# Sigmoid and root taken off VectorE, and a recurrence's steps placed two heads sooner, in a four-pass decoder kernel

## The chip, the cores and the metric

The kernel runs on all 8 cores of one Trainium2 chip. The batch of 16 sequences of 256 tokens is split two to a core, and the cores never exchange data. The metric is the device time of the slowest core, in microseconds (us). Before the change it is 297.28 us, the median of three runs (296.82 to 298.05).

## The reference

Six residual blocks on x of 128 channels: feed-forward, mixer attention, feed-forward, expert attention, gated linear attention, expert attention. The two last kinds matter here.

```python
# gated linear attention (16 heads of 8), once between the two expert attentions
gk = log_sigmoid(x @ Wg1 @ Wg2 + bg2) / 16
S  = exp(gk)[..., None] * S + k[..., None] * v[..., None, :]      # per token
o  = einsum('bhdv,bhd->bhv', S, q) * SCALE
o  = o * rsqrt(mean(o * o, axis=-1) + EPS) * g_norm_w             # the root
g  = x @ Wg
x  = x + (o * (g * sigmoid(g))) @ Wo                              # the sigmoid

# expert attention (8 heads of 64, 8 experts), run twice
sel    = argmax(sigmoid(x @ w_gate))                 # one expert a head and token
values = value_experts[sel](x);  attn = softmax(causal(q k))
x      = x + 0.5 * sum over heads of output_experts[sel](attn @ values) * gate
```

## The kernel before

A core keeps its two sequences in on-chip memory from start to end. Expert attention is made for one sequence at a time, so there are four **passes**, numbered 0 to 3: `r = 0, 1` are the first expert attention of sequences 0 and 1, `r = 2, 3` the second. Beside a pass, in the same engines' queues, runs other work that is independent of it: beside pass 0 the second sequence's mixer end and feed-forward, beside passes 1 and 2 the gated linear attention of sequence 0 and 1 (functions `gla_*`), beside pass 3 nothing. Behind its expert products each pass also issues the front of the pass after it (`moe_front_*`: layer norm, gate logits, queries, keys).

Each engine executes its instructions strictly in the order written. Where work beside a pass goes is written out by hand: a pass has **points** 0 (start), 1 to 8 (head h done, first half), 9 to 16 (probabilities of head h turned), 17 (attention products issued) and 18 to 33 (expert product g issued, 18 + g). Generators yield a point ahead of each step, and `beside.until(point)` runs the steps whose point has come. The tables `GLA_AT`, `END_AT`, `FFN_AT` and `FRONT_AT` hold these points for each engine. In pass 0 the points of `END_AT` and `FFN_AT` are counted from 100. On GpSimd the points only order its own list, which here is one list with nothing between.

A pass goes like this. First half: TensorE makes scores of head pairs (L1100, L1102) and 16 value products (`expert_values`, L1117 to L1119), two per point, into two banks in turn; VectorE takes the row maxima (`largest`, L1293) and the chosen expert's values (`select`, L1281), and TensorE's product j waits for selection j - 2. ScalarE exponentiates (L1214) and copies the turned probabilities (L1223). The reciprocal of the softmax sums (L1309) becomes a coefficient that TensorE turns (L1133), ScalarE copies (L1230), and the SyncE queue stores to memory (L1261) and loads back spread over partitions (L1266); `COEFS_AT[r]` is the head behind which this stands. Second half: attention products (`weigh`, L1156); VectorE scales their two halves by the loaded coefficients (L1318), makes 16 masked picks (L1326, three buffers, so pick g waits for expert product g - 3), and TensorE makes 16 expert products (`expert_outputs`, L1170). The last step adds the result to x (L1331).

The gated linear attention's chain: layer norm (L164 to L183; the root is a power on GpSimd, L174), turned norm (L198), low-rank, q and k products (L1376 to L1378), gate factor and value rows (L1381, L427), values split in a high part (ScalarE, L437) and a low part (VectorE, L444), values spread over rows in four chunks (L452), outer products and scans (L465, L476), states times queries on GpSimd (L485, two halves), their sums on TensorE (L495, two halves), rows turned (L1407), squares (L1454), mean (L1505, L1507), root (a guess by Ln and Exp on ScalarE, L207 and L208, refined on VectorE, L213 to L215), scaling (L1510), gate product (GpSimd, L1484), turned (L1412), copied (L1459), output product (L1417), residual (L1514). The gate's sigmoid is Exp on ScalarE (L1448), plus one on GpSimd (L1473), reciprocal on VectorE (L1502).

Of the kernel before, what the change touches and what calls it, by code (L numbers as in the profile page):

```python
# [456 lines left out]
def outer_and_scan(dve, s, v_bank, v_bias, n, chunk):  # L457
# [4 lines left out]
    for e in (2 * chunk, 2 * chunk + 1):  # L462
        v = v_bank[:, (e % 2) * T:(e % 2 + 1) * T]
        if v_bias is None:
            ins = dve.tensor_tensor(s.kv[:, e, :], v, s.kT[:, n, :], ALU.mult)  # L465
        else:
            ins = dve.scalar_tensor_tensor(s.kv[:, e, :], v, v_bias[:, e:e + 1], s.kT[:, n, :], ALU.add, ALU.mult)
        ins.then_inc(s.kv_done, 1)
# [870 lines left out]
def gla_stage(nc, k):  # L1339
# [15 lines left out]
    (s.low_psum, s.low_ready, s.gate_psum, s.gate_exp_ready, s.gate_ready, s.one_added, s.sigmoid_ready, s.o_sq_ready,
     s.z_ready, s.guess_ready, s.on_ready, s.gated_ready, s.on_turned, s.onT_ready, s.out_ready, s.x_done, s.oT_ready,
     s.o_rows, s.bg_ready) = s.sems(
        "low_psum", "low_ready", "gate_psum", "gate_exp_ready", "gate_ready", "one_added", "sigmoid_ready", "o_sq_ready",
        "z_ready", "guess_ready", "on_ready", "gated_ready", "on_turned", "onT_ready", "out_ready", "x_done", "oT_ready",
        "o_rows", "bg_ready")  # L1360
# [404 lines left out]
```

## Time and profile before

| | us |
|---|---|
| runs | 296.82, 297.28, 298.05 |
| profiled execution | 296.38 |
| its span, core 1 (the slowest) | 294.6 |
| spans of cores 0 to 7 | 290.0, 294.6, 291.5, 294.5, 290.8, 293.5, 293.0, 290.5 |
| busy on core 1: TensorE, VectorE | 262.6 (89%), 213.0 (72%) |
| busy on core 1: ScalarE, GpSimd | 124.7 (42%), 56.9 (19%) |

The span runs from the first to the last instruction of a core. In the rows below PE is TensorE, DVE VectorE, ACT ScalarE, POOL GpSimd, SPq SyncE's queue, and L170 is line 170 of the kernel. In a timeline the columns are start, duration, engine, line, operation, output and inputs with their shapes, count, and in brackets the idle time of that engine just before, with what ended it. A row with a count merges instructions that follow each other; a row's duration reaches to the end of the last of them, so neighbouring rows overlap by a few tenths.

### The profile page before, as it was taken

To read this page: it belongs to the slowest core of one execution; us is meant where nothing else is said; L and a number is where in the kernel's file an instruction comes from. 1 tells how busy PE (TensorE), PEld (TensorE's weight loads), DVE (VectorE), ACT (ScalarE), POOL (GpSimd) and SP (SyncE) were. 2 spreads that over 40 slices of the span, in tenths; PEclk is the share of its full clock that TensorE was granted. 3 is DMA by queue.
4 is the path that set the end of the run, shared out by engine and by line. 5 is a ranking of instruction groups with operands and counts; after the bars stand their busy time and mean duration, and the time that the engine had idled before them with its cause. 6 is when DMAs were issued, how large, how long until landed. Compare 5 with 4: busy or idle time off the path is not lost.

```text
span 294.6 us, 5158 instructions; the slowest of 8 cores (290.0 to 294.6 us)
## 1 busy us (share of the span) xinstructions
PE 262.6 (89%) x1933; PEld 198.7 (67%) x1933; DVE 213.0 (72%) x532; ACT 124.7 (42%) x356; POOL 56.9 (19%) x57
## 2 busy tenths in 40 slices
PE   8878799998799998789999788799987969999896
PEld 6556576447655566789767457796764759867696
DVE  2648978938396547575869987579698966797683
ACT  2154365832578971013378411215971104377000
POOL 5222005991100000120000441200035121000000
PEclk9999999999999999699999999999998999999999
DMA  7994000000009320000191200005702000066200
GB/s 170 321 334 174 0 2 0 3 0 2 0 4 200 88 75 0 2 0 2 22 238 33 72 2 2 0 0 129 164 5 72 0 0 2 23 163 140 57 2 18
DMA packets 7433, 18.57 MB, mean 63 GB/s; under 512 B 944, under 2 KB 4464, under 8 KB 7152
## 3 DMA queue, kind: packets, MB, share of 16 engines
q1 hardware_dynamic: 7408, 18.24, 23.7%
q8 instruction: 15, 0.25, 0.4%
q14 instruction: 10, 0.08, 0.1%
HBM read 17.81 MB, written 0.43 MB: 62 GB/s over the span
## 4 chain that ended last, share of the span: by engine, by line
PE 51%; DVE 27%; issue 7%; POOL 6%; ACT 5%; DMA 3%; POOLq 0%; SPq 0%; DVEq 0%; ACTq 0%
PE bank L1170 14%; DVE all_states L476 5%; PE bank L191 4%; PE bank L1117 4%; PE bank L809 3%; DVE mixer_vaug L1281 3%; PE bank L1119 3%; PE bank L1118 3%; DVE all_turned_place L1326 2%; PE bank L793 2%; DVE all_norm L183 2%; POOL all_rstd L174 2%; PE bank L1102 2%; PE bank L1100 2%; POOL all_prod L485 2%
## 5 line engine op out<-in xcount | busy, mean ns | idle before, releaser
L1281 DVE COPY_PREDICATED mixer_vaug<-moe_onehot,bank 128x512 f32<-128x512 uint32 x64 | 45.1, 728 | 15.9 <-PE bank L1119 15.7
L1170 PE MATMUL bank<-all_pack_moe_o,all_turned_place 128*128 128x128 f32 x352 | 46.8, 283 | 4.3 <-DVE all_turned_place L1326 4.0
L1170 PEld LDWEIGHTS bank<-all_pack_moe_o,all_turned_place 128*128 128x128 f32 x352 | 43.4, 197 | 6.3 <-issue 3.5
L191 PE MATMUL bank<-all_clock_rows 128*128 128x256 bf16 x275 | 38.5, 288 | 1.1 <-POOL all_clock_rows L239 1.1
L1326 DVE TENSOR_TENSOR all_turned_place<-moe_masks,mixer_probs 128x512 f32<-128x512 bf16 x44 | 30.7, 716 | 12.1 <-PE bank L1170 11.9
L1117 PE MATMUL bank<-all_experts_high,moe_n_high 128*128 128x512 f32 x64 | 30.7, 480 | 4.2 <-DVE mixer_vaug L1281 4.1
L191 PEld LDWEIGHTS bank<-all_clock_rows 128*128 128x128 bf16 x275 | 26.8, 103 | 9.6 <-issue 2.9
L1214 ACT ACTIVATE mixer_probs<-mixer_probs,moe_minus_max 128x128 f32<-128x128 f32 x64 | 28.3, 444 | 5.9 <-DVE moe_minus_max L1293 5.8
L476 DVE TENSOR_TENSOR_SCAN all_states<-all_decay,all_states 128x256 f32<-128x256 f32 x32 | 27.5, 899 | 0.0
L1223 ACT ACTIVATE all_turned_place<-bank,moe_top_gate 128x256 f32<-128x256 f32 x64 | 23.2, 418 | 10.0 <-PE bank L1143 9.8
L174 POOL TENSOR_TENSOR all_rstd<-all_var_eps,all_minus_half 128x2 f32<-128x2 f32 x12 | 8.8, 731 | 90.9 <-DVE all_var_eps L169 90.7
L1119 PE MATMUL bank<-all_experts_high,moe_n_low 128*128 128x512 f32 x64 | 25.5, 398 | 0.0
L1118 PE MATMUL bank<-all_low_moe_v,moe_n_high 128*128 128x512 f32 x64 | 25.2, 394 | 0.0
L1170 PE MATMUL bank<-all_pack_moe_o,moe_picked 128*128 128x128 f32 x160 | 22.5, 286 | 1.7 <-DVE moe_picked L1326 1.4
L1170 PEld LDWEIGHTS bank<-all_pack_moe_o,moe_picked 128*128 128x128 f32 x160 | 20.3, 199 | 2.6 <-DVE moe_picked L1326 2.6
L1117 PEld LDWEIGHTS bank<-all_experts_high,moe_n_high 128*128 128x128 f32 x64 | 12.0, 188 | 13.2 <-DVE mixer_vaug L1281 9.9
L485 POOL TENSOR_TENSOR all_prod<-all_states,all_qT 128x1024 f32<-128x1024 f32 x6 | 14.2, 2373 | 30.3 <-DVE all_states L476 30.3
L1293 DVE CUSTOM_DVE_ANT_0 mixer_probs<-bank,all_pack_moe_masks 128x128 f32<-128x128 f32 x64 | 19.0, 355 | 1.0 <-PE bank L1102 0.6
L1326 DVE TENSOR_TENSOR moe_picked<-moe_masks,mixer_probs 128x512 f32<-128x512 bf16 x20 | 15.0, 751 | 2.3 <-PE bank L1170 1.6
L1143 PE MATMUL bank<-all_pack_ffn,mixer_probs 128*128 128x128 f32 x96 | 16.2, 278 | 0.2
L1143 PEld LDWEIGHTS bank<-all_pack_ffn,mixer_probs 128*128 128x128 f32 x96 | 11.4, 140 | 5.7 <-ACT all_turned_place L1223 2.7
L1119 PEld LDWEIGHTS bank<-all_experts_high,moe_n_low 128*128 128x128 f32 x64 | 12.1, 189 | 2.8
(212 smaller groups left out, 440.4 us busy)
## 6 DMA issues: line engine op xcount, KB each, us to landing
moe_masks<-masks_out SPq DMA_DIRECT2D x32, 256.0 KB, 6.2
all_pack_moe_v<-in_moe_v SPq DMA_DIRECT2D x1, 2048.0 KB, 16.7
all_pack_moe_o<-in_moe_o SPq DMA_DIRECT2D x1, 2048.0 KB, 22.4
moe_coefs<-coefs_out SPq DMA_DIRECT2D x8, 256.0 KB, 4.1
all_pack_mix_back<-in_mix_back SPq DMA_DIRECT2D x1, 640.0 KB, 8.9
all_pack_moe_front<-in_moe_front SPq DMA_DIRECT2D x1, 608.0 KB, 11.2
all_pack_mix_front<-in_mix_front SPq DMA_DIRECT2D x1, 581.5 KB, 7.0
all_pack_gla<-in_gla SPq DMA_DIRECT2D x1, 520.5 KB, 22.9
```

The costliest lines, as they stand in the source:

```text
L191: pe.matmul(k.bank[bank][:, T:2 * T], k.clock_rows[:, 0:P], k.clock_rows[:], start=fresh, stop=True, skip_group_check=True)
L476: dve.tensor_tensor_scan(s.M[:, e, :], s.decay[:, n, :], s.kv[:, e, :], 0.0, ALU.mult, ALU.add).then_inc(s.scan_done, 1)
L485: eng.tensor_tensor(s.prod[:, e, :], s.M[:, e, :], s.qT[:, n, :].unsqueeze(1).broadcast_to([P, D // 2, T]), ALU.mult).then_inc(s.prod_read ...
L1117: pe.matmul(out, high, k.experts_high[:, e, :], start=True, stop=False)
L1118: pe.matmul(out, high, k.experts_low[:, e, :], start=False, stop=False)
L1119: pe.matmul(out, low, k.experts_high[:, e, :], start=False, stop=True).then_inc(s.experts_ready, 1)
L1143: ins = pe.transpose(s_banks[h % 2][:, b * P:(b + 1) * P], s.probs[:, h, b * P:(b + 1) * P], w["ident"])
L1170: ins = pe.matmul(acc[:, t * C:(t + 1) * C], s.picked[g % 3][:, j, t * P:(t + 1) * P], w["moe_o"][:, p, e + j, :], start=(g == 0 and j == ...
L1214: ins = act.activation(s.probs[:, h, at], s.probs[:, h, at], ACT.Exp, scale=-1.0, bias=s.minus_max[:, h, t:t + 1], accum_out=s.sums[:, t * ...
L1223: ins = act.activation(s.probsT[:, h, at], s_banks[h % 2][:, at], ACT.Copy, scale=s.top_gate[:, t * EH + h:t * EH + h + 1])
L1281: dve.copy_predicated(s.values[:, t, :, :], s.onehot[:, t, :, e:e + 1].bitcast(U32).broadcast_to([P, EH, EK]), e_banks[j % 2][:, :].rearra ...
L1326: dve.tensor_tensor(s.picked[g % 3], s.masks[:, p, e:e + 2, :], s.oT[:, p, :].unsqueeze(1).broadcast_to([P, 2, T]), ALU.mult).then_inc(s.p ...
```

## The change

On ScalarE, q and k are copied ahead of the gate factors and behind a wait of their own (`qk_psum`), and the sigmoid is made whole: Exp, Ln of one plus it, Exp of the negative. GpSimd drops the addition of one and gains the root, a power of 128x32 elements. VectorE drops the reciprocal and the refinement. The outer products of a chunk become one instruction. Steps of the recurrence move to earlier points, some to half points (`until(AT_HEAD + 2 * p - 0.5)`, between a pair's scores or maxima and its values); the second sum of the states moves from behind the attention products to ahead of them, the coefficients one head later in passes 1 and 2, the gate on ScalarE from point 12 to 17. The mixer's end and the feed-forward beside pass 0 move one or two points forward, and the next pass's front one expert product back on TensorE. GpSimd's `minus_half` grows to 32 columns.

```diff
-GLA_AT = {"tensor": (3, 5, 6, 7, 8, 9, 11, 12, 14, 17, 18, 22, 23), "scalar": (3, 3, 5, 6, 6, 7, 12, 20, 20, 27, 30),
-          "pool": (2, 8, 13, 13, 14, 14, 14), "vector": (0, 1, 6, 8, 10, 12, 13, 16, 20, 22, 24)}
+GLA_AT = {"tensor": (2.5, 4, 4.5, 6.5, 7, 8, 10, 11, 13, 16, 17, 22, 23), "scalar": (2, 3, 4, 4, 4, 5, 17, 17, 20, 27),
+          "pool": (0, 4, 12, 12, 17, 17, 20, 21), "vector": (0, 0.5, 4.5, 7, 8, 10, 12, 20, 21, 25)}
...
-END_AT = {"tensor": (115, 116, 117), "scalar": (116,), "vector": (115, 118)}
-FFN_AT = {"tensor": (120, 121), "scalar": (120,), "pool": (118, 119), "vector": (118, 119, 124)}
-FRONT_AT = {"tensor": (25, 26, 26, 27), "scalar": (31, 32, 32, 32), "pool": (20, 20), "vector": (25, 25, 30, 32, 33)}
+END_AT = {"tensor": (114, 115, 116), "scalar": (115,), "vector": (114, 116)}
+FFN_AT = {"tensor": (119, 120), "scalar": (119,), "pool": (116, 118), "vector": (116, 118, 123)}
+FRONT_AT = {"tensor": (26, 27, 27, 28), "scalar": (31, 32, 32, 32), "pool": (25, 25), "vector": (25, 26, 31, 32, 33)}
...
-COEFS_AT = (2, 2, 2, 1)
+COEFS_AT = (2, 3, 3, 1)
...
     # outer_and_scan, where v has no bias
+        dve.tensor_tensor(s.kv[:, 2 * chunk:2 * chunk + 2, :], v_bank[:, :].rearrange("p (e t) -> p e t", t=T),
+                          s.kT[:, n, :].unsqueeze(1).broadcast_to([P, 2, T]), ALU.mult).then_inc(s.kv_done, 2)
...
     # moe_tensor and moe_vector, ahead of a pair's values
+        beside.until(AT_HEAD + 2 * p - 0.5)
...
     # gla_scalar
+    act.wait_ge(s.qk_psum, n + 1)
+    act.activation(s.kT[:, n, :], v[:, T:2 * T], ACT.Copy)
+    act.activation(s.qT[:, n, :], v[:, 0:T], ACT.Copy).then_inc(s.qkT_ready, 1)
+    yield at[3]
     act.wait_ge(s.qkz_ready, n + 1)
...
-    act.activation(s.gate[:], x[:, 0:TILES * C], ACT.Copy)
-    act.activation(s.gate_exp[:], x[:, 0:TILES * C], ACT.Exp, scale=-1.0).then_inc(s.gate_exp_ready, 1)
+    chain.link(act.activation(s.gate_exp[:], x[:, 0:TILES * C], ACT.Exp, scale=-1.0))
+    act.activation(s.gate[:], x[:, 0:TILES * C], ACT.Copy).then_inc(s.gate_exp_ready, 1)
+    chain.link(act.activation(s.gate_exp[:], s.gate_exp[:], ACT.Ln, bias=1.0))
+    act.activation(s.gate_exp[:], s.gate_exp[:], ACT.Exp, scale=-1.0).then_inc(s.sigmoid_ready, 1)
...
-    root_guess(act, chain, s, s.ms, n)
...
     # gla_pool
-    pool.tensor_scalar(s.gate_exp[:], s.gate_exp[:], 1.0, None, ALU.add).then_inc(s.one_added, 1)
...
+    pool.wait_ge(s.z_ready, n + 1)
+    pool.tensor_tensor(s.rs[:], s.ms[:], k.minus_half[:], ALU.pow).then_inc(s.root_ready, 1)
...
     # gla_vector
-    dve.wait_ge(s.one_added, n + 1)
-    dve.reciprocal(s.gate_exp[:], s.gate_exp[:]).then_inc(s.sigmoid_ready, 1)
...
-    refine_root(dve, chain, s, s.ms, n)
+    dve.wait_ge(s.root_ready, n + 1)
```

## Rows read from the trace of the kernel before

**Rows 1.** Cores: span and mean granted clock, core 0.
```profile
core 0: 290.0 us, clock 0.994
```

**Rows 2.** Timeline, VectorE, updates of x: core 0, pass 0; core 1, passes 0 and 1.
```profile
138.11 0.42 DVE L1331 SCALAR_TENSOR_TENSOR all_x<-bank,all_x 128x256 f32<-128x256 f32 x1 [0.78 <-PE bank L1170]
...
141.85 0.42 DVE L1331 SCALAR_TENSOR_TENSOR all_x<-bank,all_x 128x256 f32<-128x256 f32 x1 [0.79 <-PE bank L1170]
...
197.75 0.42 DVE L1331 SCALAR_TENSOR_TENSOR all_x<-bank,all_x 128x256 f32<-128x256 f32 x1 [0.79 <-PE bank L1170]
```

**Rows 3.** Windows (stretch, length, busy PE PEld DVE ACT POOL, clock, DMA): cores 0, 1.
```profile
120.50:127.00 6.50, 5.90 (x52) 5.50 (x50) 4.83 (x14) 0.53 (x2) 0.70 (x1) 1.00 0.01 3
...
120.50:127.00 6.50, 6.48 (x32) 6.49 (x33) 2.97 (x5) 0.38 (x1) 0.00 (x0) 0.54 0.01 3
```

**Rows 4.** Timeline, TensorE, pass 0, expert products and the next front's norm.
```profile
117.98 1.16 PE L1170 MATMUL bank<-all_pack_moe_o,all_turned_place 128*128 128x128 f32 x8 [1.22 <-DVE all_turned_place L1326]
120.52 2.07 PE L1170 MATMUL bank<-all_pack_moe_o,moe_picked 128*128 128x128 f32 x8 [1.38 <-DVE moe_picked L1326]
...
130.16 0.42 PE L198 MATMUL bank<-all_pack_ffn,all_norm 128*128 128x128 f32 x2 [0.50 <-DVE all_norm L183]
```

**Rows 5.** Timeline, VectorE, pass 1, between the halves.
```profile
171.43 1.75 DVE L1502 RECIPROCAL mixer_qk<-mixer_qk 128x256 f32<-128x256 f32 x1 [0.90 <-POOL mixer_qk L1473]
173.10 0.63 DVE L1318 TENSOR_TENSOR mixer_probs<-bank,moe_coefs 128x512 f32<-128x512 f32 x1
```

**Rows 6.** Timeline, TensorE, pass 1, second half.
```profile
170.58 2.39 PE L1156 MATMUL bank<-all_turned_place,mixer_vaug 128*64 128x128 f32 x28 [0.24 <-DVE mixer_vaug L1281]
172.90 0.64 PE L495 MATMUL bank<-all_prod,all_pack_mix_back 128*32 128x256 f32 x8
...
186.05 0.41 PE L198 MATMUL bank<-all_pack_ffn,all_norm 128*128 128x128 f32 x2 [1.26 <-DVE all_norm L183]
...
192.19 1.06 PE L1170 MATMUL bank<-all_pack_moe_o,all_turned_place 128*128 128x128 f32 x8
193.08 1.06 PE L1170 MATMUL bank<-all_pack_moe_o,moe_picked 128*128 128x128 f32 x8
```

**Rows 7.** Timeline, VectorE, pass 1, the low part of the values.
```profile
153.65 0.69 DVE L444 TENSOR_TENSOR all_v_parts<-bank,all_v_parts 64x512 fp32r<-64x512 f32 x1 [1.59 <-ACT all_v_parts L437]
```

**Rows 8.** Timeline, ScalarE, pass 1, behind the last probabilities.
```profile
173.61 0.38 ACT L1451 ACTIVATE mixer_qk_sq<-bank 128x256 f32<-128x256 f32 x1 [5.18 <-PE bank L495]
```

**Rows 9.** Coefficients: SyncE's timeline (passes 1, 3), VectorE's (pass 3), L1266's landing.
```profile
160.90 0.73 SPq L1261 DMA_DIRECT2D coefs_out<-moe_coefsT  x2
162.69 1.26 SPq L1266 DMA_DIRECT2D moe_coefs<-coefs_out  x2
...
267.04 0.73 SPq L1261 DMA_DIRECT2D coefs_out<-moe_coefsT  x2
...
275.67 0.69 DVE L1318 TENSOR_TENSOR mixer_probs<-bank,moe_coefs 128x512 f32<-128x512 f32 x1 [2.03 <-DMA moe_coefs<-coefs_out]
...
DMA to landing us min/median/max: 3.7/4.1/4.4
```

**Rows 10.** Timeline, VectorE, pass 1, mean of squares and scaling.
```profile
176.49 0.59 DVE L1505 TENSOR_REDUCE gla_ms<-mixer_qk_sq 128x32 f32<-128x256 f32 x1
...
179.08 0.42 DVE L1510 TENSOR_TENSOR mixer_on<-bank,gla_rs 128x256 f32<-128x256 f32 x1
```

**Rows 11.** GpSimd: groups by line and shape (count, busy, mean ns); timeline rows of pass 0.
```profile
L485 POOL TENSOR_TENSOR all_prod<-all_states,all_qT 128x1024 f32<-128x1024 f32 x6 | 14.2, 2373 | 30.3 <-DVE all_states L476 30.3
...
L1475 POOL TENSOR_TENSOR mixer_qk<-mixer_qk,all_pack_gla 128x256 f32<-128x256 f32 x2 | 1.3, 640 | 0.0
...
117.24 0.69 DVE L1326 TENSOR_TENSOR all_turned_place<-moe_masks,mixer_probs 128x512 f32<-128x512 bf16 x1
...
117.41 1.06 POOL L174 TENSOR_TENSOR all_rstd<-all_var_eps,all_minus_half 128x2 f32<-128x2 f32 x1 [40.31 <-DVE all_var_eps L169]
...
128.66 0.70 POOL L174 TENSOR_TENSOR all_rstd<-all_var_eps,all_minus_half 128x2 f32<-128x2 f32 x1 [8.75 <-DVE all_var_eps L169]
```

More of the change, by code:

```diff
@@ L461, in outer_and_scan @@
     dve.wait_ge(s.v_ready, of(n, chunk + 1, D // 2))
[L462 to L468, printed above, removed]
+    if v_bias is None:
+        dve.tensor_tensor(s.kv[:, 2 * chunk:2 * chunk + 2, :], v_bank[:, :].rearrange("p (e t) -> p e t", t=T),
+                          s.kT[:, n, :].unsqueeze(1).broadcast_to([P, 2, T]), ALU.mult).then_inc(s.kv_done, 2)
+    else:
+        for e in (2 * chunk, 2 * chunk + 1):
+            dve.scalar_tensor_tensor(s.kv[:, e, :], v_bank[:, (e % 2) * T:(e % 2 + 1) * T], v_bias[:, e:e + 1],
+                                     s.kT[:, n, :], ALU.add, ALU.mult).then_inc(s.kv_done, 1)
     if chunk == 0:
@@ L1301, in moe_vector @@
         largest(2 * p + 1)
+        beside.until(AT_HEAD + 2 * p - 0.5)
         for h in (2 * p, 2 * p + 1):
@@ L1351, in gla_stage @@
     s.ms = s.sb("ms", [P, TILES * H])
-    s.guess = s.sb("guess", [P, TILES * H])
     s.rs = s.sb("rs", [P, TILES * H])
     s.minus_bg = s.sb("minus_bg", [P, 1])
[L1355 to L1360, printed above, removed]
+    (s.low_psum, s.low_ready, s.gate_psum, s.gate_exp_ready, s.gate_ready, s.sigmoid_ready, s.o_sq_ready,
+     s.z_ready, s.root_ready, s.on_ready, s.gated_ready, s.on_turned, s.onT_ready, s.out_ready, s.x_done, s.oT_ready,
+     s.o_rows, s.bg_ready, s.qk_psum) = s.sems(
+        "low_psum", "low_ready", "gate_psum", "gate_exp_ready", "gate_ready", "sigmoid_ready", "o_sq_ready",
+        "z_ready", "root_ready", "on_ready", "gated_ready", "on_turned", "onT_ready", "out_ready", "x_done", "oT_ready",
+        "o_rows", "bg_ready", "qk_psum")
     return s
@@ L1377, in gla_tensor @@
     pe.matmul(v[:, 0:T], w["gla_q"], s.nT[:, n, :], start=True, stop=True)
-    pe.matmul(v[:, T:2 * T], w["gla_k"], s.nT[:, n, :], start=True, stop=True)
+    pe.matmul(v[:, T:2 * T], w["gla_k"], s.nT[:, n, :], start=True, stop=True).then_inc(s.qk_psum, 1)
     yield at[2]
@@ L1437, in gla_scalar @@
     value_high(act, s, u, n)
-    yield at[3]
-    act.activation(s.kT[:, n, :], v[:, T:2 * T], ACT.Copy)
-    act.activation(s.qT[:, n, :], v[:, 0:T], ACT.Copy).then_inc(s.qkT_ready, 1)
     yield at[4]
@@ L1455, in gla_scalar @@
     yield at[9]
-    root_guess(act, chain, s, s.ms, n)
-    yield at[10]
     act.wait_ge(s.on_turned, n + 1)
@@ L1481, in gla_pool @@
     yield at[6]
+    pool.wait_ge(s.z_ready, n + 1)
+    pool.tensor_tensor(s.rs[:], s.ms[:], k.minus_half[:], ALU.pow).then_inc(s.root_ready, 1)
+    yield at[7]
     pool.wait_ge(s.on_ready, n + 1)
@@ L1499, in gla_vector @@
     yield at[7]
-    dve.wait_ge(s.one_added, n + 1)
-    dve.reciprocal(s.gate_exp[:], s.gate_exp[:]).then_inc(s.sigmoid_ready, 1)
-    yield at[8]
     dve.wait_ge(s.o_sq_ready, n + 1)
@@ L1507, in gla_vector @@
     dve.tensor_scalar(s.ms[:], s.ms[:], 1.0 / D, RMS_EPS, ALU.mult, ALU.add).then_inc(s.z_ready, 1)
-    yield at[9]
-    refine_root(dve, chain, s, s.ms, n)
+    yield at[8]
+    dve.wait_ge(s.root_ready, n + 1)
     dve.tensor_tensor(s.on[:].rearrange("p t (e h) -> p t e h", h=H), u[:, 0:TILES * C].rearrange("p (t e h) -> p t e h", e=D, h=H),
                       s.rs[:].rearrange("p (t h) -> p t h", h=H).unsqueeze(2).broadcast_to([P, TILES, D, H]), ALU.mult).then_inc(s.on_ready, 1)
-    yield at[10]
+    yield at[9]
     dve.wait_ge(s.out_ready, n + 1)
@@ L1551, in build @@
         k.clock_rows = k.sb("clock_rows", [P, T], BF16)
-        k.minus_half = k.sb("minus_half", [P, TILES])
+        k.minus_half = k.sb("minus_half", [P, TILES * H])
         k.w_ffn = k.sb("w_ffn", [P, C])
```

## The prediction, made before the changed kernel was run

> **What bounds the kernel now.** First the cores: the time is that of the slowest, core 1 with 294.6 us; core 0 needs 290.0 at 0.994 of the clock [rows 1]. The two differ by the end of pass 0: its last update of x (L1331) starts at 138.11 us on core 0 and at 141.85 on core 1 [rows 2]. The windows say why: from 120.5 to 127 us core 1 is granted 0.54 of the clock (about 1.2 GHz), core 0 all of it (2.4 GHz) [rows 3]. TensorE had stood twice on core 1 just before, for 1.22 and 1.38 us, both times for VectorE's picks (L1326) [rows 4].
>
> Then passes 1 and 2, which carry the recurrence in the same order: pass 1, from 141.85 to 197.75, lasts 55.9 us [rows 2]; it is read here and counted twice. The timeline shows two halves. Up to the values' last selection VectorE and TensorE hand each other single steps. Behind it VectorE waits 0.90 us for GpSimd's added 1.0 (L1473) and then holds the reciprocal L1502 until L1318 starts at 173.10 [rows 5]. The attention products (L1156) that L1318 needs are earlier: their last 28 matmuls start at 170.58 and take 2.39 us, and 12 of them complete the first two pairs, so 171.6, or 171.8 with a hand-over [rows 6]. So the sigmoid holds the second half up by 1.3 us. In the second half TensorE works through 16 expert products of 0.89 us each, with the recurrence's end and the next pass's front between them; it stands where that chain is late, longest for the layer norm (1.26 us before L198 at 186.05) [rows 6].
>
> **The change, part by part, on core 1's profiled execution (296.38 us).**
>
> *Recurrence earlier (first half of passes 1, 2).* Norm, decay and low part come sooner, but the order is then set by TensorE: projections, gate factors and value rows now stand ahead of head 4's values instead of behind head 5's. VectorE stands 1.59 us there today, before the low part [rows 7]. Laying the rows' durations out in the new order (a "replay" below) I get 1.5 there again. ScalarE's new wait for q and k (`qk_psum`) holds back the factors, the value rows' high part and so this low part, but TensorE makes q and k before any of their inputs, so it waits for nothing new. The scans end some 1.2 us earlier, but the four selections behind them have no scan between them any more and follow TensorE's step, one in 1.1 to 1.4 us, so this gain does not reach the last selection. Two things push back. The coefficients' reciprocal comes one head later and behind a chunk of scans; TensorE reaches its transpose some 2.5 us before it and stands in front of heads 4 to 7. And the second sum of the states (0.64 us [rows 6]) now stands ahead of the attention products, partly under a wait for a selection. I get 170.2 to 170.9 for the last selection (today about 170.5), and 172.2 for the first two pairs. The merged outer product (one 128x512 for two 128x256) changes under 0.1 us a chunk; counted at nothing.
>
> *Sigmoid off VectorE.* The wait and the reciprocal go: 1.3 us a pass at most. ScalarE gets Ln and Exp in place of two root instructions, and does them in its idle 5.18 us [rows 8]; without that cover they would cost about 0.8, two of its instructions of 0.4. What is late next is the coefficients' trip through memory: coefsT now comes at about 165.1 (replay) instead of 160.9. In pass 1 the trip's second load is issued about 2.4 us after the first store and lands 4.1 later, 6.5 in all; in pass 3 it is 8.6 (267.04 to 275.67, when L1318 starts behind it) [rows 9]. So it lands at 171.6 to 173.7, and L1318 starts between 172.2 and 173.7: between 0.9 sooner and 0.6 later than 173.10. I take 172.6: **0.5 us a pass**.
>
> *Root on GpSimd, chain to the next norm.* Today the scaling L1510 starts 5.98 us behind L1318 (179.08) [rows 10]. New: two scalings and three picks (3.35 us from 173.10 to the sum's start, less hand-overs), the sum and its scaling (0.8), the root R, hand-overs 0.1: 4.25 + R. Pick 3 lies beside R and is free. R is nowhere in the trace at this width. The nearest row is the same operation on 2 columns, 0.70 us [rows 11]. If a further column costs what a multiplication's does, (2373 - 640)/768 = 2.26 ns, 30 columns add 0.07; if all columns cost like these two, R is 16 x 0.70 = 11.2. One such power that lay beside a pick took 1.06 [rows 11]. I take R = 1.5, near the row and about the geometric middle of the two additions (0.86). Then L1510 starts 5.75 behind L1318, 0.25 sooner. From L1510 to the turned norm it is 6.97 today (179.08 to 186.05); pick 7 leaves that chain, as the residual and the statistics now follow each other: 0.6 less. So the norm is turned 0.85 sooner, and nine instead of eight expert products are behind TensorE by then (they fit: 9 x 0.89 and 0.9 of the recurrence, from 1.4 behind L1318, end at 10.3; the norm comes at 12.1). The rest of the pass is one product shorter: 0.85 + 0.89 = **1.75 us a pass**, and each microsecond of R above 1.5 takes one away, as `on` holds up pick 4 and TensorE has none left.
>
> The Trainium skill, GPSIMD Engine Reference (4.1, Engine selection), advises VectorE for elementwise work, as two-input operations on GpSimd are about twice as slow. The multiplications of [rows 11] agree with its 2.6 cycles an element at 1.2 GHz (3.1); by that figure, an estimate from the page, R would be 0.77 and the time 1.5 us below my forecast. The same page (1, Specifications) says that GpSimd's SBUF interface is shared with VectorE's two-SBUF-input instructions; the pow of 1.06 beside a pick agrees.
>
> *Pass 0.* The mixer's end and the feed-forward go one head forward: o_rows behind head 5, the output product ahead of the attention products (equal work, 0.66 us, moved), and the residual and its statistics (1.4 us on VectorE) are done by the time the first pairs are ready (replay: 114.5 against 114.0 today). So the norm no longer stands between picks 0 and 2. The two waits of 1.22 and 1.38 become 0.25 and 0.5, and with the front one product later the 0.50 before it [rows 4] goes; some 0.3 comes back at the wait for the low part: **2.0 us**. If TensorE then keeps its clock, another 3.0 (cores with the low stretch update x 3 us later [rows 2]). I count half, **1.5**, since the standing shrinks to a third and does not vanish.
>
> Sum: 2.0 + 1.5 + 2 x (0.5 + 1.75) = 8.0. 296.38 - 8.0 = 288.4; the profiled execution lies 0.9 below the median of the runs (297.28), so **289.3 us**.
>
> **Rivals.**
> 1. *The root's price per column* (slower). The time is 289.3 + 2 x (R - 1.5): no gain from R = 5.5, and 308.7 at R = 11.2. For it: 0.70 us for two columns, where a multiplication shows 0.06 beyond its columns (640 - 256 x 2.26 ns). Against it: such a small instruction may be all entry.
> 2. *The coefficients land late.* As in pass 3, where VectorE waited 2.03 us for them [rows 9]: L1318 at 173.7, so 2 x 1.1 lost against my sum: 291.5. For it: coefsT comes 4 us later; against it, pass 1's trip of 6.5.
> 3. *The low clock stays or moves.* TensorE still stands in short pieces, and any one of eight cores sets the time: the 1.5 is lost and a stretch in pass 1 or 2 adds up to 3.0: 291 to 294. For it: other stretches have it too on other cores; against it, less standing everywhere.
> 4. *The change doesn't bring VectorE's gain to the end*, because TensorE's step sets the second half as well: the idle pieces that I remove come back one product later: 296 to 298. Against it: the idle pieces in the rows have named releasers on the chain that is shortened.
>
> **How the numbers follow.** Forecast 0.52 (own range 285.5 to 292.5), rival 2 0.13, rival 3 0.12, rival 4 0.09, rival 1 0.14. A measurement tells about 0.5% here, 1.5 us. Faster by more: 0.52 + 0.13 + 0.12 = 0.77; within: 0.09; slower: 0.14. The range from 285 (clock kept, R = 0.8, L1318 at 172.2) to 296.5 (R near 5, or rival 4's lower part) leaves some 0.05 below and 0.15 above.
>
> **What would show it.** R is read off GpSimd's 128x32 row: up to 2 us the sum holds, from 5.5 it falls. Pass 1's L1318 should start some 172.6 - 141.85 = 30.75 us after the update of x that ends pass 0 (31.25 today); if it names the coefficients' DMA as its releaser, rival 2 is there. Between picks 0 and 2 of pass 0 TensorE should stand under 0.8 us, and the clock there should read 1.00 on the cores that have 0.5 to 0.75. Pass 1 should last about 53.7 us. I am wrong if TensorE's standing in the second halves does not fall, or if the first halves get longer by more than 0.5 us.

## The result: 301.84 us, slower than before by 1.6%

The changed kernel takes 301.84 us (median, 301.37 to 301.99), the kernel before 297.05 beside it on the same chip: a ratio of 1.0156, 95% interval 1.0124 to 1.0189. Forecast were 289.3 us and a range of 285 to 296.5. The time lies outside the range, on the side of rival 1. All times here are medians of runs in which no die ran at a lower clock than the other; one of e9's four (299.94 us, two cores at 0.887) did, and is left out.

The page of the changed kernel, its slowest core (core 3): the clock row of the 40 slices, and the shares of the chain that ended last, by engine and by line.

```profile
span 300.2 us, 5148 instructions; the slowest of 8 cores (297.1 to 300.2 us)
...
PEclk9999999999999999999999897999999869999999
...
PE 53%; DVE 21%; issue 9%; POOL 7%; ACT 6%; DMA 2%; POOLq 0%; SPq 0%; DVEq 0%; ACTq 0%
PE bank L1170 16%; PE bank L191 4%; DVE all_states L476 4%; POOL gla_rs L1483 4%; PE bank L1117 4%; DVE mixer_vaug L1282 3%; PE bank L809 3%; PE bank L1118 3%; PE bank L1119 3%; PE bank L1143 2%; PE bank L793 2%; DMA moe_coefs<-coefs_out 2%; PE bank L973 1%; PE bank L1102 1%; PE bank L1100 1%
```

L1483 is the root on GpSimd: two instructions hold 4% of the whole span, about 12 us. The clock row dips in both passes that carry the recurrence (on this core twice in pass 1: the first time, at 170 us, behind a wait of 3.71 us for the coefficients, see e2). The rest of the reading is on core 0, whose pass 1 has no other low stretch (a stretch at about half the clock); where other cores differ, it is said. Some lines have moved: the update of x is L1333 (L1331 before), the scaling of the two halves L1320 (L1318), the picks L1328 (L1326), mean and scaling of the recurrence L1504, L1506 and L1509 (L1505, L1507, L1510).

Timeline of VectorE, changed kernel, core 0, pass 1:

```profile
135.88 0.42 DVE L1333 SCALAR_TENSOR_TENSOR all_x<-bank,all_x 128x256 f32<-128x256 f32 x1 [0.73 <-PE bank L1170]
...
166.93 0.69 DVE L1320 TENSOR_TENSOR mixer_probs<-bank,moe_coefs 128x512 f32<-128x512 f32 x1 [2.00 <-DMA moe_coefs<-coefs_out]
...
170.90 0.69 DVE L1328 TENSOR_TENSOR all_turned_place<-moe_masks,mixer_probs 128x512 f32<-128x512 bf16 x1
176.91 0.42 DVE L1509 TENSOR_TENSOR mixer_on<-bank,gla_rs 128x256 f32<-128x256 f32 x1 [5.33 <-POOL gla_rs L1483]
...
197.26 0.42 DVE L1333 SCALAR_TENSOR_TENSOR all_x<-bank,all_x 128x256 f32<-128x256 f32 x1 [0.73 <-PE bank L1170]
```

Four differences of start times split the pass, and serve for all runs below: update of x to first scaled product, to the recurrence's scaling, to the next update of x, and their sum. Before, on core 1, they are 31.25, 5.98, 18.67, in all 55.90 [rows 2, 5, 10]. After: 31.05, 9.98, 20.35, in all 61.38. So the first part is nearly as forecast on this core (30.41 to 32.76 on the others), the second is 4.0 longer (9.98 to 10.00 on all), and the third, which should have been shorter by 1.5, is 1.7 longer (19.34 to 20.26 on the others).

The second part is GpSimd's root, which answers to [rows 11]: first its group by line and shape (core 3; busy sum and mean ns), then its row in the timeline of core 0.

```profile
L1483 POOL TENSOR_TENSOR gla_rs<-gla_ms,all_minus_half 128x32 f32<-128x32 f32 x2 | 11.6, 5816 | 11.2 <-DVE gla_ms L1506 11.2
```

```profile
171.06 5.82 POOL L1483 TENSOR_TENSOR gla_rs<-gla_ms,all_minus_half 128x32 f32<-128x32 f32 x1 [4.58 <-DVE gla_ms L1506]
```

R, taken as 1.5 us, is 5.82. VectorE stands 5.33 us in front of L1509, and with it picks 4 to 6, which are queued behind. TensorE's timeline (core 0) shows what follows, where [rows 6] have products of 0.89 apart.

```profile
171.64 1.16 PE L1170 MATMUL bank<-all_pack_moe_o,all_turned_place 128*128 128x128 f32 x8 [0.15 <-DVE all_turned_place L1328]
178.00 2.08 PE L1170 MATMUL bank<-all_pack_moe_o,all_turned_place 128*128 128x128 f32 x8 [5.20 <-DVE all_turned_place L1328]
...
180.29 1.91 PE L1170 MATMUL bank<-all_pack_moe_o,moe_picked 128*128 128x128 f32 x8
```

TensorE stands 5.20 us, and the products behind take 1.9 to 2.1 us where 1.06 to 1.16 is usual. The windows of core 0 (columns as in [rows 3]) tell why: the granted clock is full while TensorE stands at first, and 0.50 (1.2 GHz) from its return at 178 until about 184.

```profile
174.00:176.00 2.00, 0.00 (x0) 0.00 (x0) 0.00 (x0) 0.00 (x0) 2.00 (x1) 1.00 0.00 0
...
178.00:180.00 2.00, 2.00 (x9) 2.00 (x10) 1.67 (x2) 0.00 (x0) 0.52 (x1) 0.50 0.00 0
...
184.00:186.00 2.00, 2.00 (x19) 2.00 (x19) 1.34 (x7) 0.00 (x0) 1.07 (x1) 0.98 0.00 0
```

Pass 0 went the other way. First the window of core 1 that answers to [rows 3], then TensorE's timeline of core 3 beside [rows 4]:

```profile
120.50:127.00 6.50, 6.40 (x56) 6.02 (x55) 5.31 (x14) 0.45 (x2) 1.08 (x1) 1.00 0.00 0
```

```profile
115.59 2.18 PE L1170 MATMUL bank<-all_pack_moe_o,all_turned_place 128*128 128x128 f32 x16 [0.38 <-DVE all_turned_place L1328]
...
124.89 0.41 PE L198 MATMUL bank<-all_pack_ffn,all_norm 128*128 128x128 f32 x2
```

The standings of 1.22, 1.38 and 0.50 are down to one of 0.38, the clock on core 1 reads 1.00 where it read 0.54, and all eight cores read 1.00 there. Pass 0 ends at 135.88 on core 0 (138.11 before).

### The profile page after: what moved, and what is told of

The parts are those of the page before. It is cut to its first block, busy times and chain, and to the rows that moved or that the text cites. A ratio compares the mean times of both kernels' runs of the same rounds, so it can differ in the third digit from the quotient of the medians.

```text
span 300.2 us, 5148 instructions; the slowest of 8 cores (297.1 to 300.2 us)
## 1 busy us (share of the span) xinstructions
PE 260.3 (87%) x1933; PEld 200.5 (67%) x1933; DVE 208.6 (69%) x516; ACT 125.4 (42%) x356; POOL 68.2 (23%) x57
## 4 chain that ended last, share of the span: by engine, by line
PE 53%; DVE 21%; issue 9%; POOL 7%; ACT 6%; DMA 2%; POOLq 0%; SPq 0%; DVEq 0%; ACTq 0%
PE bank L1170 16%; PE bank L191 4%; DVE all_states L476 4%; POOL gla_rs L1483 4%; PE bank L1117 4%; DVE mixer_vaug L1282 3%; PE bank L809 3%; PE bank L1118 3%; PE bank L1119 3%; PE bank L1143 2%; PE bank L793 2%; DMA moe_coefs<-coefs_out 2%; PE bank L973 1%; PE bank L1102 1%; PE bank L1100 1%
## 5 line engine op out<-in xcount | busy, mean ns | idle before, releaser
L1170 PE MATMUL bank<-all_pack_moe_o,all_turned_place 128*128 128x128 f32 x352 | 48.0, 289 | 14.4 <-DVE all_turned_place L1328 14.0
L1170 PEld LDWEIGHTS bank<-all_pack_moe_o,all_turned_place 128*128 128x128 f32 x352 | 44.3, 202 | 16.6 <-DVE all_turned_place L1328 11.0
L1328 DVE TENSOR_TENSOR all_turned_place<-moe_masks,mixer_probs 128x512 f32<-128x512 bf16 x44 | 30.7, 715 | 9.1 <-PE bank L1170 8.7
L174 POOL TENSOR_TENSOR all_rstd<-all_var_eps,all_minus_half 128x2 f32<-128x2 f32 x12 | 9.5, 794 | 87.0 <-DVE all_var_eps L169 86.9
L1170 PE MATMUL bank<-all_pack_moe_o,moe_picked 128*128 128x128 f32 x160 | 23.3, 292 | 0.7 <-DVE moe_picked L1328 0.7
L1170 PEld LDWEIGHTS bank<-all_pack_moe_o,moe_picked 128*128 128x128 f32 x160 | 21.2, 206 | 1.2 <-DVE moe_picked L1328 1.2
L1117 PEld LDWEIGHTS bank<-all_experts_high,moe_n_high 128*128 128x128 f32 x64 | 12.0, 188 | 10.5 <-DVE mixer_vaug L1282 7.6
L1328 DVE TENSOR_TENSOR moe_picked<-moe_masks,mixer_probs 128x512 f32<-128x512 bf16 x20 | 14.8, 742 | 2.5 <-PE bank L1170 2.3
L1483 POOL TENSOR_TENSOR gla_rs<-gla_ms,all_minus_half 128x32 f32<-128x32 f32 x2 | 11.6, 5816 | 11.2 <-DVE gla_ms L1506 11.2
## 6 DMA issues: line engine op xcount, KB each, us to landing
all_pack_moe_front<-in_moe_front SPq DMA_DIRECT2D x1, 608.0 KB, 10.5
```

Of the source, the lines that this page charges most:

```text
L1117: pe.matmul(out, high, k.experts_high[:, e, :], start=True, stop=False)
L1170: ins = pe.matmul(acc[:, t * C:(t + 1) * C], s.picked[g % 3][:, j, t * P:(t + 1) * P], w["moe_o"][:, p, e + j, :], start=(g == 0 and j == ...
L1328: dve.tensor_tensor(s.picked[g % 3], s.masks[:, p, e:e + 2, :], s.oT[:, p, :].unsqueeze(1).broadcast_to([P, 2, T]), ALU.mult).then_inc(s.p ...
L1483: pool.tensor_tensor(s.rs[:], s.ms[:], k.minus_half[:], ALU.pow).then_inc(s.root_ready, 1)
```

## The experiments

Theory A: the root's price at 32 columns is all of the loss, by itself and by the clock that its standing takes away; the rest of the change gains what was forecast. Theory B: the late coefficients (rival 2; VectorE names their DMA ahead of L1320 above) take the gain. "The root back" below means: guess on ScalarE and refinement on VectorE, as before.

**Root back, coefficients back, both** (e1, e2, e3: the changed kernel with one part undone, or both).

```diff
 # e1, e3
+    root_guess(act, chain, s, s.ms, n)
...
-    pool.tensor_tensor(s.rs[:], s.ms[:], k.minus_half[:], ALU.pow).then_inc(s.root_ready, 1)
...
-    dve.wait_ge(s.root_ready, n + 1)
+    refine_root(dve, chain, s, s.ms, n)
 # e2, e3
-COEFS_AT = (2, 3, 3, 1)
+COEFS_AT = (2, 2, 2, 1)
```

> The changed kernel with the root back on ScalarE (Ln, Exp) and VectorE (three refining instructions); all else as changed. Theory A (the root): GpSimd's power of 32 columns takes 5.8 us, VectorE stands 5.33 for it with the picks queued behind, TensorE 4.1, and TensorE's clock is halved for some 6 us behind that, about 2.5 us more. Per pass 1.2 us of the old root come back, so 2 x (5.3 + 2.5 - 1.0) = 13.6 less: 288 us (286 to 291). Theory B (the coefficients): the late half comes from the coefficients' landing behind the attention products, 2 to 3.7 us in pass 1 and 1.4 to 2.7 in pass 2, and the root is mostly under that: 298 to 301 us.

> The changed kernel with the coefficients made one head sooner in passes 1 and 2, as before; all else as changed, the root on GpSimd. Theory A: the root's price stays, and what the landing costs (waits of 2 to 3.7 us in pass 1 and 0 to 2.7 in pass 2, of which 1.4 would be spent on the attention products anyway) comes back: 298 us (296.5 to 300). Theory B: the whole loss is here: 293 us or less.

> The changed kernel with both the root and the coefficients as before. Theory A with the landing as a second, smaller term: 285 us (283 to 288). Theory B: 292 us, what e2 gives. If neither is the cause (the earlier recurrence or the pass-0 part loses): 295 us or more.

Measured: e1 288.07 us, ratio to before 0.9721 (0.9649 to 0.9794); e2 302.5, 1.0183 (1.0126 to 1.0241); e3 288.89, 0.9728 (0.9675 to 0.978). VectorE's timeline of e1, core 0:

```profile
135.55 0.42 DVE L1333 SCALAR_TENSOR_TENSOR all_x<-bank,all_x 128x256 f32<-128x256 f32 x1 [0.73 <-PE bank L1170]
...
166.29 0.69 DVE L1320 TENSOR_TENSOR mixer_probs<-bank,moe_coefs 128x512 f32<-128x512 f32 x1 [1.68 <-DMA moe_coefs<-coefs_out]
...
171.59 0.42 DVE L1509 TENSOR_TENSOR mixer_on<-bank,gla_rs 128x256 f32<-128x256 f32 x1
...
189.59 0.42 DVE L1333 SCALAR_TENSOR_TENSOR all_x<-bank,all_x 128x256 f32<-128x256 f32 x1 [0.73 <-PE bank L1170]
```

The parts are 30.74, 5.30, 18.00, in all 54.04: with the root back the kernel is faster than before by 2.8%, and theory A has its number. Theory B falls: by it e1 was to take 298 us or more and e2 293 or less. The smaller term that theory A left to the landing (e2 298, e3 285) did not come either. With the coefficients early, L1320 of e2 starts 30.99 behind the update of x on core 0 (31.05 after), and now waits for TensorE.

```profile
135.25 0.42 DVE L1333 SCALAR_TENSOR_TENSOR all_x<-bank,all_x 128x256 f32<-128x256 f32 x1 [0.73 <-PE bank L1170]
...
166.24 0.69 DVE L1320 TENSOR_TENSOR mixer_probs<-bank,moe_coefs 128x512 f32<-128x512 f32 x1 [1.36 <-PE bank L1156]
```

The DMA that the changed kernel names was late indeed: in its pass 1 seven of eight cores name it, and L1320 starts 31.05 to 32.76 behind the update on them, 30.41 on core 4, where the attention products (L1156) release it. But the coefficients' place also moves the products. e1 and e3 differ in it alone; where L1156 releases L1320, that starts 30.39 behind the update in e1 (core 5) and 30.84 in e3 (core 0). The rows, VectorE: core 3 of the changed kernel, core 5 of e1, core 0 of e3.

```profile
168.45 0.69 DVE L1320 TENSOR_TENSOR mixer_probs<-bank,moe_coefs 128x512 f32<-128x512 f32 x1 [3.71 <-DMA moe_coefs<-coefs_out]
...
166.07 0.69 DVE L1320 TENSOR_TENSOR mixer_probs<-bank,moe_coefs 128x512 f32<-128x512 f32 x1 [1.36 <-PE bank L1156]
...
166.55 0.69 DVE L1320 TENSOR_TENSOR mixer_probs<-bank,moe_coefs 128x512 f32<-128x512 f32 x1 [1.37 <-PE bank L1156]
```

So the early trip takes the landing away and sets the products back by 0.45 us. In the time of the slowest core no gain is left of it: e2 302.5 beside 301.84, e3 288.89 beside 288.07. A releaser in a row tells who was last, and not what is gained without it.

**The root alone** (e4: the kernel before with the root on GpSimd, and nothing else of the change; the edit is that of e1 turned round).

> The kernel before with the root alone moved to GpSimd at its old place (two picks between the mean and the scaling). Theory A: 5.8 less the 1.2 of the old root and less what two picks hide more, so 3.5 to 4.5 us a pass, and a halved clock of 1 to 2.5 behind: 306 us (303 to 311). Theory B: the root is hidden: 297 us (296 to 299).

Measured: 306.33 us, ratio 1.0311 (1.0262 to 1.0361). The timelines of GpSimd and of VectorE, core 0:

```profile
174.18 5.84 POOL L1481 TENSOR_TENSOR gla_rs<-gla_ms,all_minus_half 128x32 f32<-128x32 f32 x1 [3.37 <-DVE gla_ms L1508]
```

```profile
180.05 0.42 DVE L1511 TENSOR_TENSOR mixer_on<-bank,gla_rs 128x256 f32<-128x256 f32 x1 [4.70 <-POOL gla_rs L1481]
```

The power is as long in the old order of the work (5.84), and the kernel loses 9.4 us by it (296.89 beside it to 306.33): the loss belongs to the root. In the new order the same root costs 13.8 us (e1 to the changed kernel). Of the 4.4 more, 1.1 is that it replaces a shorter stretch there (5.30 from the first scaled product to the scaling in e1, 5.98 before, in two passes); the rest is not placed.

**The price per column** (e5: the kernel before, with powers and multiplications of growing width behind the last update of x).

```diff
+                    for width in (2, 4, 8, 16, 32, 64):
+                        for op in (ALU.pow, ALU.mult):
+                            pool.tensor_tensor(k.trial_out[:, place:place + width], k.trial[:, 0:width], k.trial_half[:, 0:width], op)
+                            place += width
```

> The kernel before with twelve instructions more on GpSimd, behind the last update of x, when all other engines stand: a power and a multiplication in turn on 2, 4, 8, 16, 32 and 64 columns; its time is not of interest. If the power is paid by the column, (5.82 - 0.70)/30 = 0.171 us each: 1.04, 1.73, 3.1, 5.8 and 11.3 us for 4, 8, 16, 32 and 64 columns, and the 0.36 us left at zero columns is its entry. If instead the pick beside it stretched the 5.82 in the changed kernel, 32 columns take 4.5 to 5.5 here. The multiplication should stay at 0.07 to 0.2 throughout.

GpSimd's groups; each holds one power and one multiplication, so the busy sum (the first number) is that of the pair.

```profile
L1659 POOL TENSOR_TENSOR all_trial_out<-all_trial,all_trial_half 128x64 f32<-128x64 f32 x2 | 10.8, 5431 | 0.0
...
L1659 POOL TENSOR_TENSOR all_trial_out<-all_trial,all_trial_half 128x32 f32<-128x32 f32 x2 | 5.6, 2838 | 0.0
L1659 POOL TENSOR_TENSOR all_trial_out<-all_trial,all_trial_half 128x16 f32<-128x16 f32 x2 | 3.1, 1560 | 0.0
L1659 POOL TENSOR_TENSOR all_trial_out<-all_trial,all_trial_half 128x8 f32<-128x8 f32 x2 | 1.8, 920 | 0.0
L1659 POOL TENSOR_TENSOR all_trial_out<-all_trial,all_trial_half 128x4 f32<-128x4 f32 x2 | 1.2, 606 | 0.0
L1659 POOL TENSOR_TENSOR all_trial_out<-all_trial,all_trial_half 128x2 f32<-128x2 f32 x2 | 0.9, 446 | 51.3 <-DVE all_x L1333 51.3
```

Twice the mean is 0.89, 1.21, 1.84, 3.12, 5.68, 10.86 us for 2 to 64 columns: from each width to the next 0.16 us a column (62 columns add 9.97), and about 0.57 that does not grow. The shortest of the twelve is 0.196 us, a multiplication on 2 columns; so of the power's 0.70 on two columns [rows 11] about 0.3 is columns. The longest is 10.545 us, the power on 64 columns: (10.545 - 0.70)/62 is again 0.16. On 32 columns the power takes at most 5.68 - 0.20 = 5.48 here, with nothing beside it, so the 5.82 of the changed kernel holds some 0.35 more: the expectation's other case is in it too, though small. There a pick (170.90, 0.69 us) lies beside its start, as beside the 1.06 of [rows 11], which is 0.36 over 0.70; that the pick is the cause is argued from these rows, not tested by itself. The 0.70 fits a dear column as well as a dear entry, and only a second width could tell them apart.

**The clock kept** (e6: the changed kernel, TensorE filled while it stands; the 34 matmuls' results are not used).

```diff
+        if g == 3 and r in (1, 2):
+            keep_clock(pe, k, 0, 34, fresh=True)
```

> The changed kernel with 34 matmuls on zeros behind expert product 3 of passes 1 and 2 (some 3.8 us at the full clock), where TensorE stands 4.1 us for the root. Theory A's second term (the halved clock behind the standing costs 2.3 us a pass, 20.35 against 18.0 us from the scaling to the pass's end): 301.8 - 4.6 = 297.2 us (296 to 299), and the granted clock reads 1.00 behind the root. Rival: the clock behind the standing costs nothing that the chain doesn't hide, or the extra matmuls hold up product 4: 301 to 303.

Measured: 298.14 us, ratio 1.0046 (1.0021 to 1.0071). TensorE's timeline, a window, and VectorE's timeline, all core 0:

```profile
173.06 3.88 PE L191 MATMUL bank<-all_clock_rows 128*128 128x256 bf16 x34
178.43 1.16 PE L1170 MATMUL bank<-all_pack_moe_o,all_turned_place 128*128 128x128 f32 x8 [1.49 <-DVE all_turned_place L1330]
```

```profile
176.00:184.00 8.00, 6.18 (x53) 5.65 (x52) 5.47 (x13) 0.39 (x1) 3.49 (x3) 1.00 0.00 0
```

```profile
177.35 0.42 DVE L1511 TENSOR_TENSOR mixer_on<-bank,gla_rs 128x256 f32<-128x256 f32 x1 [5.33 <-POOL gla_rs L1485]
...
195.36 0.42 DVE L1335 SCALAR_TENSOR_TENSOR all_x<-bank,all_x 128x256 f32<-128x256 f32 x1 [0.72 <-PE bank L1170]
```

The root is as long and VectorE stands as long (5.33), but the clock stays at 1.00, the product behind takes 1.16, and the third part is 18.01, as in e1. So 301.84 - 298.14 = 3.7 us of the loss is the halved clock behind the standing. Of the 10.1 that remain to e1, 2 x (9.99 - 5.30) = 9.4 is the longer stretch to the scaling, the standing itself; the other 0.7 is not placed.

**The gains, each alone** (e7: the kernel before with the new points of pass 0 and, for pass 1's front only, the later ones; e8: the kernel before with the sigmoid on ScalarE at point 17).

```diff
 # e7
-END_AT = {"tensor": (115, 116, 117), "scalar": (116,), "vector": (115, 118)}
+END_AT = {"tensor": (114, 115, 116), "scalar": (115,), "vector": (114, 116)}
 # e8
...
+    chain.link(act.activation(s.gate_exp[:], s.gate_exp[:], ACT.Ln, bias=1.0))
+    act.activation(s.gate_exp[:], s.gate_exp[:], ACT.Exp, scale=-1.0).then_inc(s.sigmoid_ready, 1)
...
-    dve.reciprocal(s.gate_exp[:], s.gate_exp[:]).then_inc(s.sigmoid_ready, 1)
```

> The kernel before with the pass-0 part of the change alone (END_AT, FFN_AT and the front's points of pass 0). My sum: 2.0 us from two standings and, where cores had the low stretch, 3.0 more; passes 1 to 3 are as before: 297 - 3.5 = 293.5 us (292 to 295). Rival: the low stretch only moves into a later pass of some core, and the slowest core gains the 2.0 alone or less: 295 to 297.

> The kernel before with the sigmoid alone moved to ScalarE (Exp, Copy, Ln, Exp behind the last probabilities), GpSimd's addition and VectorE's reciprocal gone. My sum: 1.3 us a pass, as the coefficients keep their old place: 297 - 2.6 = 294.3 us (293.5 to 295.5). Rival: TensorE's step or the coefficients' landing takes it back: 296 to 297.5.

Measured: e7 292.57 us, ratio 0.9844 (0.9795 to 0.9893), so by the ratio 4.6 us gained (3.2 to 6.1); e8 294.09, ratio 0.9899 (0.9861 to 0.9938), 3.0 gained (1.8 to 4.1). VectorE's timeline of e7, core 1 (pass 0 ended at 141.85 there before [rows 2]), and of e8, core 0:

```profile
136.07 0.43 DVE L1332 SCALAR_TENSOR_TENSOR all_x<-bank,all_x 128x256 f32<-128x256 f32 x1 [0.73 <-PE bank L1171]
```

```profile
139.58 0.42 DVE L1331 SCALAR_TENSOR_TENSOR all_x<-bank,all_x 128x256 f32<-128x256 f32 x1 [0.78 <-PE bank L1170]
...
169.50 0.69 DVE L1318 TENSOR_TENSOR mixer_probs<-bank,moe_coefs 128x512 f32<-128x512 f32 x1 [1.26 <-PE bank L1156]
```

In e8 L1318 starts 29.92 behind the update, 1.33 sooner than before, and the attention products release it: the 1.3 us that the prediction read off [rows 5, 6]. But on core 0 it is 31.05 in the changed kernel, and 30.74 in e1: the rest of the first half gives 0.8 us of it back there.

**Where the first half gives it back** (e9: e1 with the recurrence's first half, the coefficients and the second sum placed as before; e10: e1 with the coefficients and the second sum alone placed as before; e11: e9 with the second sum ahead of the attention products; e12: e9 with two outer products a chunk).

```diff
 # e9, from e1 (with COEFS_AT as before, and the factors ahead of the copies of q and k)
-GLA_AT = {"tensor": (2.5, 4, 4.5, 6.5, 7, 8, 10, 11, 13, 16, 17, 22, 23), "scalar": (2, 3, 4, 4, 4, 5, 17, 17, 20, 20, 27),
-          "pool": (0, 4, 12, 12, 17, 17, 21), "vector": (0, 0.5, 4.5, 7, 8, 10, 12, 20, 21, 25)}
+GLA_AT = {"tensor": (3, 5, 6, 7, 8, 9, 11, 12, 14, 17, 18, 22, 23), "scalar": (3, 3, 5, 6, 6, 7, 17, 20, 20, 20, 27),
+          "pool": (0, 4, 12, 12, 17, 17, 21), "vector": (0, 1, 6, 8, 10, 12, 13, 20, 21, 25)}
```

> The changed kernel with the root back on ScalarE and VectorE, and besides with the recurrence's first half (norm, decay, low part, outer products, factors), the coefficients' trip and the second sum of the states at the places they had before; the sigmoid on ScalarE, the merged outer product, pass 0 and the next pass's front stay as changed. If the earlier recurrence buys nothing (its gain does not reach the last selection, and the second sum now stands ahead of the attention products): from the update of x to the first scaled product 29.9 us, as with the sigmoid alone, in place of 30.7, so 2 x 0.8 under the 288.07 of the root put back alone: 286.4, at most 287. The rival, that the earlier recurrence does shorten the first half: 288 to 290, with 30.7 or more in that stretch.

> The changed kernel with the root back on ScalarE and VectorE, with the coefficients' trip one head sooner as before, and with the second sum of the states behind the attention products as before; all else of the recurrence's first half stays two heads sooner. If it is the sum ahead of the attention products that eats the earlier recurrence: the first scaled product about 0.5 us sooner a pass, 30.3 behind the update of x, 288.07 - 1.0 = 287. The rival, that the selections' step sets the first half whatever stands behind them: 30.7 to 30.8 and 288.1 to 288.9, as with the root and the coefficients put back.

> The kernel with the root on ScalarE and VectorE and the recurrence's first half where it was before, but with the second sum of the states ahead of the attention products, as in the changed kernel. GpSimd's second half of states times queries ends about 0.9 us after the attention products start today, so the sum's wait would hold them up by 0.9 and the sum's own 0.57: first scaled product 31.6 behind the update of x in place of 30.16, the scaling 5.3 behind it in place of 5.55, 2 x 1.2 lost: 289.9. If instead the products' wait is hidden under a selection's, 30.16 and 5.3 and 287.0.

> The kernel with the root on ScalarE and VectorE and the recurrence's first half where it was before, with two 128x256 outer products a chunk again in place of one 128x512. If the merged product costs the 0.24 us that separates the first half from that with the sigmoid alone: 29.92 behind the update of x, and 287.0. If it is the half points or the rest of the order: 30.16 and 287.5.

Measured: e9 287.35 us, ratio 0.969 (0.9625 to 0.9756); e10 289.15, 0.9763 (0.9678 to 0.9848); e11 290.74, 0.9823 (0.9776 to 0.9871); e12 286.91, 0.9684 (0.9627 to 0.9741). VectorE's timelines, core 0, of e9, e10 and e12, and TensorE's of e11, core 0:

```profile
136.77 0.42 DVE L1333 SCALAR_TENSOR_TENSOR all_x<-bank,all_x 128x256 f32<-128x256 f32 x1 [0.73 <-PE bank L1170]
...
166.93 0.69 DVE L1320 TENSOR_TENSOR mixer_probs<-bank,moe_coefs 128x512 f32<-128x512 f32 x1 [1.26 <-PE bank L1156]
...
172.48 0.42 DVE L1509 TENSOR_TENSOR mixer_on<-bank,gla_rs 128x256 f32<-128x256 f32 x1
```

```profile
135.80 0.42 DVE L1333 SCALAR_TENSOR_TENSOR all_x<-bank,all_x 128x256 f32<-128x256 f32 x1 [0.73 <-PE bank L1170]
...
166.54 0.69 DVE L1320 TENSOR_TENSOR mixer_probs<-bank,moe_coefs 128x512 f32<-128x512 f32 x1 [1.26 <-PE bank L1156]
```

```profile
136.81 0.42 DVE L1333 SCALAR_TENSOR_TENSOR all_x<-bank,all_x 128x256 f32<-128x256 f32 x1 [0.72 <-PE bank L1170]
...
166.77 0.69 DVE L1320 TENSOR_TENSOR mixer_probs<-bank,moe_coefs 128x512 f32<-128x512 f32 x1 [1.26 <-PE bank L1156]
```

```profile
164.40 0.64 PE L495 MATMUL bank<-all_prod,all_pack_mix_back 128*32 128x256 f32 x8 [0.87 <-POOL all_prod L485]
```

The first parts, with the second where it differs from 5.30: e10 30.74 and 5.55, e9 30.16 and 5.55, e11 31.26, e12 29.96 and 5.54. Core 0 has no low stretch of the clock in this half in any of them. e10 differs from e3 (30.84) in the place of the second sum alone: ahead of the attention products it costs the first half 0.10 and brings the scaling 0.25 sooner, so e10 missed its first expectation. e9 against e10: the earlier steps of the recurrence cost 0.58. e11 against e9: with the steps late, that sum waits 0.87 us for GpSimd in front of the attention products, so the earlier steps are what lets it stand there, at a price of 0.58 for a gain of 0.25. e12 against e9: the merged outer product costs 0.20 a pass, and without it the first half is that of e8 (29.92). So 0.20, 0.58 and 0.10 lead from e12 to e3; the late coefficients of e1 then bring 0.45 where the products release L1320 (30.39), and on core 0 their landing takes all but 0.10 of that again (30.74). (e9 gained 0.7 of the 1.7 us expected of it, as the earlier steps cost less than the 0.8 supposed and the later sum takes 0.25 a pass.) In the times these tenths are hardly seen: e12 is the fastest kernel here, but its interval overlaps with those of e9 and e1.

## Why the prediction was wrong

**The step that failed is the size of R.** The frame held: "4.25 + R" from L1318 to the scaling gives 10.07 with R = 5.82, and 9.98 was measured. The price R did not. The nearest row was 0.70 us for 2 columns, and the text put both readings of it, a dear entry (0.77 for 32 columns) and a dear column (11.2); it then took 1.5, "near the row" and about the geometric middle of the two additions. Being near the row in time was no reason for it, since the row's width was 16 times smaller, and no reading of the row gave the middle. Measured are 0.16 us a column, between the ends, and rival 1 with its chance of 0.14 was the case that came. Its formula gives 289.3 + 2 x (5.82 - 1.5) = 297.9.

**A term was missing from it.** Rival 1 made each microsecond of R cost one. But TensorE stands meanwhile, and [rows 3, 4] show what stood there before: two standings of 1.2 to 1.4 us ahead of a granted 0.54. The prediction used this for pass 0 and rival 3, and not for its own rival 1. e6 puts the term at 3.7 us, which brings 297.9 to 301.6 beside the 301.84 measured. That it comes so near is in part luck, as other terms of the sum missed both ways (below); from e1, 288.07 + 9.4 + 3.7 is 301.2.

**The point from which the root loses was too high as well.** For the whole change it was put at R = 5.5; for the root by itself the sum has 4.25 + R against 5.98, so R = 1.73. But the 5.98 held the old order's picks and sums; with the root left on ScalarE and VectorE the new order needs 5.30 (e1), while the way over GpSimd needs 9.98 - 5.82 = 4.16 beside R. So moving the root gains only under R = 1.14: even at the assumed 1.5 it would have lost 0.36 a pass, hidden in a sum with edits that gain.

**What spoke for a cheap column.** The estimate from the Trainium skill, GPSIMD Engine Reference (3.1, Elementwise), was R = 0.77. Its figure is that of an addition; the multiplications of [rows 11] agree with it, the power, at 5.82, is 7.6 times the estimate, and the measurement decides. The advice of the same page of the Trainium skill (4.1, Engine selection) is to do elementwise additions, multiplications and maxima on VectorE; for the power this case points the same way: 288.07 us with the root back (e1), 301.84 without.

**Pass 0** was forecast 2.0 + 1.5 and gave 4.6 (e7). The first term is borne out: 138.11 to 135.88 is 2.23 on core 0, which had no low stretch. The clock was counted half and came back whole in this pass: the four cores with a low stretch before (1, 3, 5, 6) ended it at 141.08 to 141.85, 2.2 to 3.7 behind the others, and end it at 135.56 to 136.07 in e7. A little of rival 3 came too: core 1, the slowest of e7, is granted 0.50 from 182 to 184 us instead, in pass 1, which lasts 57.04 there (55.90 before).

**The sigmoid, the coefficients and the recurrence's place**: L1318 was forecast at 30.75 behind the update. On core 0 it is 31.05 after and 30.74 in e1, on the other cores 30.41 to 32.76 and 30.39 to 31.38, so that core 0 of e1 meets it is luck in part. The 1.3 of the sigmoid is as read (e8). Of what the text named as pushing back, the second sum costs 0.10 (e10, e3), and the late coefficients let the products come 0.45 sooner and land behind them: the sign of rival 2 was there on seven cores, and yet an earlier trip gains nothing (e2, e3). The merged outer product was counted "at nothing" and costs 0.20 (e12), 0.05 a chunk. The steps moved to earlier points, which the text took as neither gain nor loss for the last selection, cost 0.58 (e9, e10).

**From the scaling to the end** the prediction had 0.6 + 0.89 less than the 18.67 of before. One product shorter holds: from the turned norm to the update of x 10.78 in e1 against 11.70 [rows 2, 6]. The 0.6 does not: the norm is turned 7.22 behind the scaling against 6.97 [rows 6, 10]. First TensorE's timeline (core 1 before, then core 0 of e1), then GpSimd's (the same).

```profile
180.74 0.44 PE L1412 MATMUL bank<-all_pack_ffn,mixer_oT 128*128 128x128 f32 x2 [0.74 <-POOL mixer_oT L1484]
...
172.66 1.16 PE L1170 MATMUL bank<-all_pack_moe_o,all_turned_place 128*128 128x128 f32 x8 [0.51 <-DVE all_turned_place L1328]
173.66 0.38 PE L1414 MATMUL bank<-all_pack_ffn,mixer_oT 128*128 128x128 f32 x2
...
178.81 0.41 PE L198 MATMUL bank<-all_pack_ffn,all_norm 128*128 128x128 f32 x2
```

```profile
184.54 0.72 POOL L174 TENSOR_TENSOR all_rstd<-all_var_eps,all_minus_half 128x2 f32<-128x2 f32 x1 [3.85 <-DVE all_var_eps L169]
...
176.94 1.08 POOL L174 TENSOR_TENSOR all_rstd<-all_var_eps,all_minus_half 128x2 f32<-128x2 f32 x1 [3.75 <-DVE all_var_eps L169]
```

Pick 7 left the chain between residual and statistics, but two things take that back. At L1414 a whole product stands ahead in TensorE's queue: it starts 2.07 behind the scaling, 1.66 before. And the pick now lies beside the norm's own power on GpSimd, which takes 1.08 in place of 0.72.

Without the root the gains came to 8.8 us (296.89 beside it to 288.07, e1) where the sum had 8.0, which is luck in part too: pass 0 brought 1.1 more than counted and the stretch from L1318 to the scaling 0.68 a pass instead of 0.25, with no root moved, and the rest of the pass 0.67 instead of 1.49. The miss in the time is almost whole one price with no row of its own width, and the standing that it makes.

## What to carry to other kernels

Where an operation has only a narrow row, put the chance on both readings of that row, per instruction and per column, or keep the edit apart from the others in the sum: its own break-even (here R = 1.14 us) says at once that it can lose much and gain little. An engine that waits on a chain costs more than the wait where TensorE's clock falls behind it. And a releaser in brackets is the last of several: before a gain is booked, look for the next one, and ask whether the edit moves that one too.
